# Gathers of the weights moved behind the second gate block, group transposes and group exponentials each moved one place later, in an adaLN and mixture-of-experts kernel

## The diff under test

On TensorE, in chunks 2 to 5, `gather(c - 1)` moves from ahead of `shared_up(c, 1)` to behind it, where it stood already in chunks 1 and 6; and in all chunks from 2 on `groups_to_rows(c - 2)` moves from ahead of `shared_down(c - 1, 1)` to behind it. On VectorE `group_totals(c - 1)` moves behind `shared_mul(c, 1)` in chunks 2 to 5. On ScalarE `groups_exp(c - 1)` stands behind the tanh, the high half of h and `shared_high(c, 1)` in chunks 1 to 6; before, it stood ahead of the tanh in chunks 2 to 5 and directly behind it in chunks 1 and 6. Chunk 7 keeps its gather and exponential places. GpSimd's list stays as it is, and so does every operation's work.

```diff
--- before.py
+++ after.py
@@ -523,10 +523,10 @@
                 shared_up(c, 0)
                 if c == 0:
                     h_products(2)
+                if c >= 1:
+                    shared_down(c - 1, 1)
                 if c >= 2:
                     groups_to_rows(c - 2)
-                if c >= 1:
-                    shared_down(c - 1, 1)
                 if c == 1:
                     h_products(3)
                 logits(c)
@@ -537,10 +537,10 @@
                 if c == NCH - 1:
                     pe.wait_ge(h_lo, NCH)
                     g_products(0, pA)
-                if 2 <= c and c != NCH - 2:
+                if c == NCH - 1:
                     gather(c - 1)
                 shared_up(c, 1)
-                if c in (1, NCH - 2):
+                if 1 <= c < NCH - 1:
                     gather(c - 1)
                 shared_down(c, 0)
 
@@ -791,15 +791,11 @@
                     groups_exp(c - 1)
                     return
                 logits_exp(c)
-                if 2 <= c and c != NCH - 2:
-                    groups_exp(c - 1)
-                    shared_tanh(c, 1)
-                else:
-                    shared_tanh(c, 1)
-                    groups_exp(c - 1)
+                shared_tanh(c, 1)
                 if c < NCH - 2:
                     h_high(c + 2)
                 shared_high(c, 1)
+                groups_exp(c - 1)
 
             for c in range(NCH):
                 phase1(c)
```

## The computation

```python
q_emb = relu(cond @ W3 + b3)
h = relu(((n * x + x.sum(1, keepdims=True)) * q_emb[:, None, :]) @ W2 + b2)

scores = softmax(h @ gate_weight.T)
topk_w, topk_idx = top_k(scores, 6)
w_dense = zeros((T, 64)).at[arange(T)[:, None], topk_idx].add(topk_w)
flat = w_dense[:, inv_mapping]                 # (T, 8 groups, 8 keys)
scalar = flat.sum(-1)                          # group totals
soft = softmax(where(flat == 0, -1e9, flat))   # group weights

def fused_linear(x, W, qa, qb, scale, w):      # w: soft of this group
    mix = einsum('tkh,tk->th', einsum('tkr,khr->tkh', einsum('th,krh->tkr', x, qa), qb), w)
    return x @ W.T + scale * mix
# expert f: xe = h + w @ muW.T
#           fused_linear(silu(fused_linear(xe, gate)) * fused_linear(xe, up), down)
y = einsum('fth,tf->th', outs, scalar)
sh = silu(h @ sh_gate.T) * (h @ sh_up.T) @ sh_down.T
out = x + y + sh
```

## Baseline

| | before |
|---|---|
| time, median of 3 runs | 886.28 us (885.63 to 886.28) |
| profiled execution, its own time | 884.84 us |
| span of its profile | 883.0 us |
| TensorE matmul (PE) busy | 854.7 us, 97% of the span |
| TensorE weight load (PEld) busy | 665.9 us, 75% |
| VectorE (DVE) busy | 668.8 us, 76% |
| ScalarE (ACT) busy | 552.9 us, 63% |
| GpSimd (POOL) busy | 248.7 us, 28% |
| mean granted TensorE clock | 0.995 |
| chain that ended last, by engine | PE 86%, DVE 5%, ACT 3%, issue 3%, DMA 2% |
| PE, wait that ended on DVE L963 in the first 150 us | 8 times, 8.2 us in all |

### Profiler output for the unedited kernel

One profiled execution on the slowest core, in us unless ns is written; L12 is line 12 of the kernel. 1 busy time (PEld: TensorE's weight loads), 2 busy tenths in 40 slices (PEclk: granted clock), 3 DMA queues, 4 the chain that ended last, 5 costly groups with the idle time before them and its releaser, 6 DMA issues.

```text
span 883.0 us, 14270 instructions
## 1 busy us (share of the span) xinstructions
PE 854.7 (97%) x3608; PEld 665.9 (75%) x3608; DVE 668.8 (76%) x1049; ACT 552.9 (63%) x956; POOL 248.7 (28%) x246
## 2 busy tenths in 40 slices
PE   8899998899999999999999999999999999999996
PEld 5566666688778877887788878887888778877874
DVE  5787865677777777777777787777777777777775
ACT  3455556666666666666666666666666666666663
POOL 4555442322132213221322122223222322211110
PEclk9999999999999999999999999999999999999999
DMA  6312125222332232222422242224222422222223
GB/s 225 104 25 50 26 74 187 69 71 79 117 92 73 70 131 89 73 73 67 149 68 71 71 135 72 73 71 142 73 73 73 141 81 73 73 70 71 71 95 146
DMA packets 44533, 79.21 MB, mean 90 GB/s; under 512 B 9120, under 2 KB 10656, under 8 KB 43488
## 3 DMA queue, kind: packets, MB, share of 16 engines
q1 hardware_dynamic: 41020, 68.42, 25.7%
q10 hardware_dynamic: 3492, 10.55, 3.4%
HBM read 70.44 MB, written 8.52 MB: 89 GB/s over the span
## 4 chain that ended last, share of the span: by engine, by line
PE 86%; DVE 5%; ACT 3%; issue 3%; DMA 2%; SPq 1%; POOL 1%; ACTq 0%; DVEq 0%; POOLq 0%
PE ps L401 85%; ACT arena_r L649 1%; DMA y<-in_xT 1%; DVE arena_f L958 1%; DVE arena_f L963 1%; DMA raw<-in_raw 1%; PE ps L481 1%; ACT arena_f L649 0%; ACT arena_f L702 0%; DVE arena_f L1118 0%; DMA arena_r<-packed_scratch 0%; DVE arena_f L1145 0%; DVE arena_f L1142 0%; PE ps L509 0%; ACT arena_f L731 0%
## 5 line engine op out<-in xcount | busy, mean ns | idle before, releaser
L649 ACT ACTIVATE arena_r<-arena_f 64x512 fp32r<-64x512 f32 (+2 forms) x472 | 297.6, 630 | 167.4 <-DVE arena_f L1109 67.9
L401 PE MATMUL ps<-h_split,arena_r 128*128 (+1 forms) x960 | 251.9, 400 | 8.0 <-DVE arena_f L963 7.4
L1280 POOL TENSOR_TENSOR arena_f<-arena_f 128x512 f32<-128x512 f32 x64 | 89.6, 1400 | 523.7 <-ACT arena_f L842 523.7
L401 PEld LDWEIGHTS ps<-h_split,arena_r 128*128 128x128 f32 x960 | 179.9, 189 | 56.5 <-issue 9.7
L401 PE MATMUL ps<-h_split,W_even 128*128 (+1 forms) x768 | 200.3, 396 | 2.6 <-DVE arena_f L1085 1.6
L401 PE MATMUL ps<-arena_r 128*128 128x512 f32 (+1 forms) x736 | 190.1, 394 | 2.9 <-DVE arena_r L1147 1.6
L401 PEld LDWEIGHTS ps<-h_split,W_even 128*128 128x128 f32 x768 | 144.2, 189 | 39.1 <-issue 3.4
L401 PE MATMUL ps<-arena_r,W_even 128*128 128x512 f32 (+1 forms) x640 | 166.8, 397 | 2.9 <-DVE arena_r L1147 2.6
L401 PEld LDWEIGHTS ps<-arena_r 128*128 128x128 f32 (+1 forms) x736 | 137.5, 188 | 36.4 <-DVE arena_r L1147 2.0
L401 PEld LDWEIGHTS ps<-arena_r,W_even 128*128 128x128 f32 (+1 forms) x640 | 120.9, 189 | 32.0 <-DVE arena_r L1147 3.1
L649 ACT ACTIVATE arena_f<-ps 64x512 f32<-64x512 f32 (+3 forms) x104 | 58.2, 561 | 92.4 <-PE ps L401 83.1
(11 more groups left out here) (93 smaller groups left out, 778.8 us busy)
## 6 DMA issues: line engine op xcount, KB each, us to landing
arena_f<-soft_scratch SPq DMA_DIRECT2D x128, 256.0 KB, 3.4
arena_r<-packed_scratch SPq DMA_DIRECT2D x192, 48.0 KB
arena_f<-soft_scratch SPq DMA_DIRECT2D x64, 128.0 KB
raw<-in_raw ACTq DMA_DIRECT2D x6, 1026.0 KB, 4.8
y<-in_xT SPq DMA_DIRECT2D x8, 512.0 KB, 4.2
out_T<-y SPq DMA_DIRECT2D x8, 512.0 KB, 3.8
packed_scratch<-arena_r SPq DMA_DIRECT2D x21, 128.0 KB
scales<-in_scale ACTq DMA_DIRECT2D x6, 384.0 KB, 5.3
```

The source lines that it names most:

```text
L401: mm = pe.matmul(out, lhsT, rhs, start=first and n == 0, stop=last and n == len(parts) - 1)
L649: return act.activation(out, in_, ACT.Copy)
L1280: pool.tensor_tensor(sA, sA, scl[cur.p], ALU.mult).then_inc(scA[cur.p], 1)
```

## Expected

TensorE was taken to bound the chunk stage; four chunks losing 1.5 us each plus 0.75 us in chunk 6 gave 6.7 us, taken as 6.3 us for shorter GpSimd operations: 892.6 us, range 889.5 to 896.0.

## On the chip

Slower: a run takes 0.61% more time than it did.

| | before | after |
|---|---|---|
| time, median | 887.38 us (18 runs) | 893.25 us (18 runs) |
| lowest to highest | 885.63 to 891.67 us | 891.13 to 896.63 us |
| ratio after / before | | 1.0061, 95% interval 1.0051 to 1.0071 |
| profiled execution, its own time | 884.84 us | 894.58 us |
| span of its profile | 883.0 us | 892.8 us |

The changed kernel is slower, by 0.61%: 5.9 us between the medians. (The "before" of this table has 15 more runs than the one above.) The busy times are the same; what grew is TensorE's idle time.

A forecast was written before the change was run, and what follows sets the result against it.

The forecast's parts named there:

- wait ahead of the gate block, gather moved into it: TensorE, ahead of the next chunk's first gate block: the gather fills part of the 0.82 us wait, leaving 0.39; gain 0.43 us.
- down product later by GpSimd's chain: Low half stands behind GpSimd's group weights: product starts 4.51 us after the gate block instead of 3.35, 1.16 us more.
- exponential behind the copy: ScalarE: moving the exponential behind the 0.62 us copy delays GpSimd's chain by about another 0.3 us.
- transposes behind the product: TensorE: transposes, which filled the gap until now, come after the down product; about 0.45 us more, estimated from their row.
- sum of the four: Loss in each of four chunks: 1.16 + 0.3 + 0.45 - 0.43 = 1.5 us.
- the fourth such sum: The last of the four chunks forecast to lose 1.5 us each; chunk 1 was said to change little.
- chunk 7: Loss that the prediction puts at chunk 6, whose order is already new: exponential 0.3 + transposes 0.45 = 0.75 us.
- The fear on the slow side: Waits near 1.6 us could make TensorE's clock fall, as after the longer wait ahead of the stretch at 0.50.
- The way to a faster kernel that the prediction named: GpSimd's chain reaches the down product in time; only four times 0.43 us is left, 884.6 us; over 0.2% faster 0.08.

## Review

### Why the prediction was right

**The main cause.** The changed kernel is slower by 0.61% (893.25 against 887.38 us) because GpSimd's group weights, which now become possible only behind the second multiply, totals and exponential, stand in its list ahead of the low half (the low-order part of an input that is split in two for precision) that TensorE's next down product needs. TensorE then waits 1.35 us for it in each of the chunks 3 to 6 and 1.66 us in chunk 7, where it waited 0 and 0.86 us. With those two calls of GpSimd exchanged in the changed kernel it took 886.48 us (ratio to the kernel before 0.9975, interval 0.9950 to 0.9999); with the same exchange in the kernel before nothing changed (0.9994, 0.9974 to 1.0014). The size of the loss has a second condition, the transposes' new place: they no longer fill that wait. With the transposes alone put back ahead of the product the kernel took 889.33 us (ratio 1.0018, 0.9995 to 1.0042), 3.9 of the 5.9 us back. Where GpSimd was in time they cost nothing behind the product: with the exchange TensorE needed 5.66 us from the gate block to the next transposes, and 5.64 us in the kernel before.

**What reading carried it.** Chunk 6 of the kernel before already had the new order of gather, totals and exponential (with the exponential ahead of ScalarE's copy of the high half, not behind it), and its rows showed both sides: the wait ahead of the gate block down to 0.39 us, and a wait of 0.86 us for GpSimd ahead of the down product. The prediction priced the other four chunks by that one. The idle time per chunk where the change aims, 0.82 us, was visible and half of it was gained; the price stood on an engine that was busy 28% of the time and whose list the diff doesn't touch. A low busy share says nothing of an engine with an order: here it was idle 6.17 us, and late. (It was idle 5.33 us at the same place before the change, and in time.)

**Term by term, per chunk.**

| term | forecast | measured |
|---|---|---|
| wait ahead of the gate block, gather moved into it | -0.43 us | 0.82 to 0.39 us, -0.43 us |
| down product later by GpSimd's chain | +1.16 us | +0.84 us: from 3.35 to 4.19 us with the exponential ahead of the copy |
| exponential behind the copy | +0.3 us | +0.2 us (4.40 against 4.19 us) |
| transposes behind the product | +0.45 us | +0.55 us (2.29 to 2.84 us from the product to the next transposes) |
| sum of the four, chunks 3 to 5 | +1.5 us | +1.12, +1.12 and +1.15 us (the last: period 14.95 to 16.10 us) |
| the fourth such sum, costs in chunk 6, gain in chunk 2 | +1.5 us | +1.18 us: +1.58 us in chunk 6 (11.09 to 12.67 us), -0.40 us in chunk 2 (16.52 to 16.12 us) |
| chunk 7 | +0.75 us | +1.46 us (from 8.72 to 10.18 us between its two gate blocks) |

The gather moved in chunks 2 to 5 and the low half came late in chunks 3 to 7, so the gain stands one chunk ahead of the cost. The split into terms depends on the order in which they are taken, as the point on the transposes shows.

- The chain term was taken too large. Chunk 7's two GpSimd operations are slower than those of the middle chunks (0.76 and 1.44 us against 0.64 and 1.27 us), 0.29 us together, nearly all of the 0.32 us. The prediction named this, but took off only 0.4 us for all chunks in place of 0.3 us in each.
- The transposes' term had the right size by luck. The prediction took it as their own time (0.43 us), come into the open. With the transposes alone put back, the next transposes started 1.87 us after the down product; with them behind the product it was 2.84 us, so their place costs 0.97 us there: their own time and a wait for ScalarE that the prediction didn't have. ScalarE can copy the transposed rows only once they are there, and the transposes of the next routing weights go to the same PSUM bank and wait for that copy (0.34 us in the rows). But the kernel before had already lost 0.42 us at this place (2.29 us), so that only 0.55 us is new.
- Chunk 7 was taken too small. The kernel before had lost nothing there behind the down product (1.91 us up to the next transposes), so the change cost the whole 0.92 us (2.83 us). Another 0.3 us went ahead of the products with the expert's raw weights; the rows name no releaser for it, so its cause stays open.
- The errors cancel, and that the total came so close is luck: 1.12 + 1.12 + 1.15 + 1.18 + 1.46 is 6.0 us, 5.7 us by the expert stage, against a forecast of 6.3 us. The expert stage passed it on to the end as forecast, as its medians show (5.9 us).
- The fear on the slow side, that waits of 1.6 us would make TensorE's clock fall, did not come true: with a wait of 1.66 us in it, the stretch from 122 to 127 us was granted 1.00, and so was 60 to 130 us as a whole. The fear was not idle, though. Ahead of chunk 1's first gate block every kernel here waits 1.51 to 1.54 us, and in two of six profiles the clock then fell to half.
- The way to a faster kernel that the prediction named, GpSimd's chain reaching the product in time, is what the exchange of the two calls makes. It saved 0.42 us per chunk against the kernel before in the middle chunks (period 14.53 against 14.95 us), the gain of the gather, and 0.25% of the time in all. Not every chunk gained: chunk 6 took 11.60 us in place of 11.09 us, as its second gate block came to wait 0.26 us for VectorE.

The table of windows of the kernel after (start:end, length, TensorE busy and count, PEclk, DMA share, GB/s) shows period and clock:

```profile
60.77:76.85 16.08, 14.00 (x58) 1.00 0.14 35
76.85:92.95 16.10, 14.02 (x58) 1.00 0.14 34
92.95:109.05 16.10, 14.02 (x58) 1.00 0.14 36
```

TensorE is busy 14.02 of 16.10 us; the 2.08 us left are 0.39 + 1.35 + 0.34 us, the three waits of the rows above. The Trainium skill, page "Perfetto Trace Analysis", section "Optimization Strategy", advises to find the gaps of the engine one is after and the semaphore behind each, and adds that a gap that repeats can mean too little SBUF or PSUM for the next tile (SBUF and PSUM are the memories on the chip). The first half is what was done here. For the second, this case shows another cause of a gap that repeats in each chunk: the 1.35 us went when two calls of GpSimd changed places, with all buffers as they were.

### What to carry to other kernels

Before work is moved on the bottleneck engine to fill a wait, follow what the moved work releases through every engine that runs its list in order, and see what else stands behind it there; a call that can't run yet blocks one that can. Look for a stage of the same kernel that has the new order already (here chunk 6) and price the change by its rows, but take each duration from the stages that the change acts on. When a filler leaves its place, see whether it filled a wait there, and whether another engine's copy of its result must now fit behind it.

### What the runs showed of the hardware

**VectorE and GpSimd hold each other up.** The same selection product of VectorE (128x256, three operands in SBUF) took 1.15 us when it came behind the start of GpSimd's low half and 0.39 us when it started ahead of GpSimd's operation. Kernel after, chunk 5, then the changed kernel with GpSimd's two calls exchanged, chunk 7:

```profile
95.94 1.27 POOL L1226 TENSOR_TENSOR arena_r<-arena_f,arena_r 128x512 fp32r<-128x512 f32 x1
...
96.34 1.15 DVE L985 SCALAR_TENSOR_TENSOR arena_f<-arena_f 128x256 f32<-128x256 f32 x1
```

```profile
116.59 0.39 DVE L985 SCALAR_TENSOR_TENSOR arena_f<-arena_f 128x256 f32<-128x256 f32 x1
116.72 0.76 POOL L1236 TENSOR_TENSOR arena_f<-arena_f 128x256 f32<-128x256 f32 x1 [0.51 <-DVE arena_f L1011]
```

In the first pair GpSimd was first, and VectorE's operation ended at 97.49, 0.28 us behind GpSimd's end at 97.21. In the second VectorE was first, and GpSimd's group weights took 0.76 us where they take 0.64 us elsewhere. The Trainium skill, page "SBUF — State Buffer", section "SBUF: two separate sides", says that an operation of VectorE with two inputs in SBUF and one of GpSimd that reads SBUF share a port pair by an exclusive lock, so that the later one waits for the whole earlier one. The trace agrees in the main, 1.15 against 0.39 us, but a little of the two overlaps: after a whole wait VectorE would have ended at 97.21 + 0.39 = 97.60, 0.11 us later than it did, and GpSimd at 116.98 + 0.64 = 117.62, 0.14 us later. A small operation can lose most: one of VectorE on 128x32 took 1.26 us in place of 0.18 us when the low half was put beside it in the kernel before. By these rows, this hold-up is also where the slower GpSimd operations of chunk 7 come from, which made the forecast of the middle chunks too large; that was read from the rows and not tried by itself.

**TensorE's clock fell after waits of 2.1 and of 1.54 us, but not each time.** Ahead of chunk 2 every kernel here waits 2.10 or 2.11 us. In five of six profiles (before, after, and three of the four runs) the granted clock then fell to half (0.50, 1.2 of 2.4 GHz); the twelve matmuls behind it took 4.58 us instead of 3.04 us in the kernel before. In the changed kernel with GpSimd's calls exchanged it stayed at 1.00 over the same stretch, so its profile is 1.5 us shorter for a reason that has nothing to do with the edit; this is one more reason why that run is judged by its medians and its period.

Ahead of chunk 1's first gate block all six wait 1.51 to 1.54 us. In the changed kernel with the transposes put back, and in the one with the exponential ahead of the copy, the clock fell there too (0.54 and 0.50 from 31 to 33 us); in the other four it stayed at 1.00, and the same twelve matmuls took 3.04 or 3.05 us. With the transposes put back:

```profile
29.21 4.59 PE L401 MATMUL ps<-h_split,arena_r 128*128 128x512 f32 x12 [1.54 <-DVE arena_f L959]
```

The 1.66 us in chunk 7 were followed by no fall. So the length of the wait alone doesn't decide it here. Table of windows, start of chunk 2, the kernel after and then that one:

```profile
46.00:48.00 2.00, 2.00 (x6) 0.50 0.00 0
```

```profile
46.00:48.00 2.00, 2.00 (x11) 1.00 0.00 0
```
